# The one-hot compare of a graph convolution reads its row of node numbers from PSUM instead of SBUF

### What does this kernel compute?

```python
def _L1_gnn_ref(x, edge_index, edge_attr, Wf, bf, Ws, bs, bn_gamma, bn_beta, ln_gamma, ln_beta):
    n = x.shape[0]
    src, dst = (edge_index[0], edge_index[1])
    z = jnp.concatenate([x[dst], x[src], edge_attr], axis=-1)
    msg = jax.nn.sigmoid(z @ Wf.T + bf) * jax.nn.softplus(z @ Ws.T + bs)
    agg = jax.ops.segment_sum(msg, dst, num_segments=n)
    ...   # batch norm, residual, layer norm, relu
    return h + x
edge_index = jnp.stack([src, dst])
x = _layernorm(x + _L0_gnn_ref(x, edge_index, L0_gnn_Wl, L0_gnn_bl, L0_gnn_Wr), axis=-1)
x = _layernorm(x + _L1_gnn_ref(x, edge_index, edge_attr_16, ...), axis=-1)
```

### What was edited?

The row of numbers is put into bank 5 of PSUM once, by a TensorE product with the identity, before the convolution begins, and the compare of the convolution reads it from there. Bank 5 held the second of two buffers for the transposed one-hots; one buffer, in bank 4, is left. So a group's transposes wait until ScalarE has copied those of the group before (`oh_copied` starts at 2, so `j + 2` asks for j copies).

```diff
-        ps_ohT = ps[:, 4:6, :].rearrange("p g (t f) -> p g t f", t=G)
+        ps_ohT = ps[:, 4, :].rearrange("p (t f) -> p t f", t=G)
+        iota_conv = ps[:, 5, 0:P]
...
+            pe.wait_ge(s["x1_copied"], NCH * 2 + 1)
+            te.matmul(iota_conv, lhsT=ident[:, :], rhs=iota[:, :], start=True, stop=True).then_inc(s["iota_put"], 1)
...
                 if ok(j):
                     pe.wait_ge(s["oh1"], j + 1)
-                    pe.wait_ge(s["oh_copied"], j + 1)
+                    pe.wait_ge(s["oh_copied"], j + 2)
                     for t in range(G):
-                        last = te.transpose(ps_ohT[:, slot % 2, t, :], oh[:, slot, t, :], ident[:, :])
+                        last = te.transpose(ps_ohT[:, t, :], oh[:, slot, t, :], ident[:, :])
                     last.then_inc(s["oh_tr"], 1)
...
-                    sc.copy(ohT[:, slot % 2, :, :], ps_ohT[:, slot % 2, :, :]).then_inc(s["oh_copied"], 1)
+                    sc.copy(ohT[:, slot % 2, :, :], ps_ohT).then_inc(s["oh_copied"], 1)
...
+            dve.wait_ge(s["iota_put"], 2)
...
-                    v.tensor_tensor(oh[:, slot, :, :], iota[:, :].unsqueeze(1).to_broadcast([P, G, P]),
+                    v.tensor_tensor(oh[:, slot, :, :], iota_conv.unsqueeze(1).to_broadcast([P, G, P]),
                                     dlo[:, bass.ds(j * G, G)].unsqueeze(2).to_broadcast([P, G, P]), ALU.is_equal)\
                         .then_inc(s["oh1"], 1)
```

### What did one profiled run look like?

The page is one execution under the profiler, slowest core; times in us unless marked ns, Lnnn a source line. Parts: engine busy times, 40 slices in busy tenths (PEclk is TensorE's granted clock), DMA queues, the critical chain, the costliest instruction groups (busy, mean ns, idle before and its releaser), DMA issues.

```text
span 4566.0 us, 58105 instructions
## 1 busy us (share of the span) xinstructions
PE 2466.7 (54%) x11759; PEld 2016.3 (44%) x11760; DVE 1972.1 (43%) x4275; ACT 1123.2 (25%) x2180; POOL 3231.5 (71%) x3248
## 2 busy tenths in 40 slices
PE   4444445455444444555444445556777777777760
PEld 3334444454334444444333344445555555555530
DVE  3122222224122222225233332225677777777758
ACT  1000000001000000001000000002677777777743
POOL 3777777775777777774777777772577777777744
PEclk7555555556555555556555555567999999999985
DMA  6222222222222222222333332221444444444420
GB/s 196 53 52 53 52 53 52 53 53 65 53 52 53 52 53 52 53 53 74 99 109 107 113 92 52 53 52 51 115 116 117 117 118 116 117 116 116 116 55 28
DMA packets 292199, 359.74 MB, mean 79 GB/s; under 512 B 174421, under 2 KB 222958, under 8 KB 291887
## 3 DMA queue, kind: packets, MB, share of 16 engines
q0 software_dynamic: 115728, 264.72, 21.9%
q1 hardware_dynamic: 174096, 90.83, 6.9%
q10 hardware_dynamic: 2352, 3.95, 0.3%
HBM read 314.20 MB, written 52.19 MB: 80 GB/s over the span
## 4 chain that ended last, share of the span: by engine, by line
POOL 56%; issue 32%; DMA 4%; PE 3%; DVE 3%; ACT 1%; POOLq 1%; ACTq 0%; DVEq 0%; SPq 0%
POOL gath L477 41%; POOL gath L496 15%; DMA gath<-y_dram,idx 2%; PE ps L637 1%; PE ps L660 1%; DMA y_dram<-work 1%; ACT work L845 0%; DMA pq<-in_dstT 0%; PE ps L608 0%; POOLq L474 0%; PE ps L724 0%; PE ps L730 0%; DVE work L1424 0%; DVE work L1421 0%; DMA gath<-q_dram,idx 0%
## 5 line engine op out<-in xcount | busy, mean ns | idle before, releaser
L477 POOL DMA_INDIRECT gath<-y_dram,idx x2352 | 2235.4, 950 | 853.6 <-issue 838.8
L608 PE MATMUL ps<-gath,work 128*128 x5952 | 1409.4, 418 | 1581.0 <-ACTq L795 1439.4
L608 PEld LDWEIGHTS ps<-gath,work 128*128 128x128 f32 x5952 | 1248.0, 313 | 1742.6 <-issue 1742.5
L1170 DVE TENSOR_TENSOR acc<-acc,ps 128x129 f32 x744 | 215.8, 290 | 2182.6 <-PE ps L608 2129.3
L496 POOL DMA_INDIRECT gath<-q_dram,idx x832 | 913.6, 1098 | 267.6 <-issue 253.2
L792 ACT COPY idx<-srcT_sb 128x4 int32 (+1 forms) x579 | 112.0, 193 | 2796.7 <-DMA gath<-y_dram,idx 2229.6
L1153 DVE SCALAR_TENSOR_TENSOR work<-ps,w_of,dstT_sb 128x512 f32<-128x512 f32 x753 | 560.0, 744 | 2.3 <-issue 2.3
L688 PE MATMUL ps<-pq,work 128*128 x1664 | 490.7, 397 | 76.4 <-DVE work L1355 42.4
L1355 DVE TENSOR_TENSOR work<-ps,gath 128x1024 f32<-128x1024 f32 x208 | 254.8, 1225 | 254.0 <-DMA gath<-q_dram,idx 125.2
L688 PEld LDWEIGHTS ps<-pq,work 128*128 128x128 f32 x1664 | 254.1, 193 | 175.8 <-issue 100.0
L893 ACT ACTIVATE work<-work 128x1024 f32<-128x1024 f32 x208 | 220.0, 1058 | 288.6 <-DVE work L1355 288.0
(11 more groups left out here) (206 smaller groups left out, 1415.9 us busy)
## 6 DMA issues: line engine op xcount, KB each, us to landing
gath<-y_dram,idx POOLq DMA_INDIRECT x2352, 2.5
ea_sb<-ea_parts SPq DMA_DIRECT2D x832, 32.0 KB
ea_parts<-pq SPq DMA_DIRECT2D x128, 196.0 KB, 2.6
gath<-q_dram,idx POOLq DMA_INDIRECT x832
y_dram<-work SPq DMA_DIRECT2D x21, 448.0 KB, 3.0
eaT_sorted<-in_eaT SPq DMA_DIRECT2D x2, 3136.0 KB, 20.0
pq<-eaT_sorted SPq DMA_DIRECT2D x16, 392.0 KB
q_dram<-work SPq DMA_DIRECT2D x7, 896.0 KB, 4.1
```

What stands on the lines that cost most here:

```text
L477: pool.indirect_dma_start(msg[:, u, 0:F], None, y_dram, bass.IndirectOffsetOnAxis(ap=idx[:, u:u + 1], axis=0)).then_inc(s_quad[q], 16)
L608: last = te.matmul(ps[:, i % OHS, 0:FA], lhsT=oh4[:, i % OHS, u, :], rhs=gath[:, bass.ds(places[i] + u * FA, FA)], start=u == 0, stop=u == ...
```

### How fast was the old version?

| what | before |
|---|---|
| time, median of 3 (lowest to highest) | 4564.14 us (4562.15 to 4565.51) |
| the profiled execution's own time, and its span | 4567.77 us, 4566.0 us |
| stretch of the convolution's steady part, 3600 to 3900 us: POOL busy | 235.05 us of 300 (214 instructions) |
| the same stretch: DVE busy | 235.42 us of 300 |
| the same stretch: PE busy, granted clock | 222.12 us of 300, 1.00 |
| the same stretch: ACT busy | 221.15 us of 300 |
| chain of work that ended last: share of gathers of line 496 | 15% |
| the same chain: POOL in all, "issue" | 56%, 32% |
| line 1374 over the whole run | x208, 142.8 us, mean 687 ns |

### What was expected?

The prediction took GpSimd's gathers to bound the convolution, with the max-and-add still holding the fourth gather. Freeing the compare and the small terms summed to about zero, 4563 us; it predicted 4562 us, range 4536 to 4570.

### Faster or slower?

| | before | after |
|---|---|---|
| median of 10 runs (lowest to highest) | 4565.65 us (4561.58 to 4568.11) | 4530.28 us (4516.56 to 4554.18) |
| the profiled execution, its span | 4567.77 us, 4566.0 us | 4545.83 us, 4544.1 us |

The spread is as telling as the median: ten runs of before lie within 6.5 us, ten runs of after within 37.6 us.

The account below looks back on a forecast made before the run.

Parts of the forecast that it names:

- GpSimd sets the pace of the convolution: In the convolution, GpSimd's gathers follow each other with 0.30 us of issue and wait almost for nothing else.
- a gather of 0.95 us is held: VectorE instructions with all inputs in SBUF hold gathers at their start; stretching adds 0.59 us per group, some 5.6 us in all.
- The compare cost the same from PSUM: Small term for the convolution's compare: 686 ns from PSUM against 0.68 us before.
- the single buffer's wait: Small term: TensorE already waits in the same step for the copy that the single buffer now asks for.
- the extra product: Small term: the added TensorE product costs under 1 us once.
- freeing it gives nothing back: The compare begins when the fourth gather is already under way, so no longer holding gathers there gains about zero.
- the period stays: The max-and-add still holds the fourth gather to the same end, its landing releasing line 1355 about 1.9 us later.
- The rival that was named: Compare, not max-and-add, holds the fourth gather's end: about 0.11 us saved in each of 208 groups, 4541 us; faster 0.31.

### Why was the prediction wrong?

**The main cause.** The kernel became 0.75% faster (ratio 0.9925, 0.9905 to 0.9946) because a gather that starts inside the compare is no longer held by it. With the compare's row put back in SBUF, and everything else of the change left in, the kernel took 4566.41 us, ratio 0.9999 (0.9989 to 1.0008) to the kernel before.

**What held.** GpSimd sets the pace of the convolution, and a gather of 0.95 us is held when it starts inside a VectorE instruction whose inputs both lie in SBUF; it then ends some 0.82 us after that instruction. In the usual rhythm of 5.6 us per group the fourth gather is held by the max-and-add and the first by the product, and the compare, which comes between, holds neither. This was right of that rhythm: the fourth gather of the kernel after still ends 0.82 us behind the max-and-add. The compare cost the same from PSUM (685 ns), the single buffer's wait cost nothing, and the extra product did not show.

**The step that failed.** The prediction said of the compare that "freeing it gives nothing back" and that "the period stays", about zero in all. It took one step in the middle of the loop, in which no gather starts inside the compare, and made it stand for all 208 groups. But the 5.6 us rhythm is one of two. When four gathers are free a group takes 4 x (0.95 + 0.30) = 5.0 us.

At the start of the loop the slow rhythm has not set in. In the kernel before the compare holds the first gather of the seventh group (1.20 us), the max-and-add then holds that group's fourth (1.21 us), and the slow rhythm stays. In the kernel after no gather is held by the compare, and 25 of the first 34 groups take 5.0 to 5.2 us. That is 14.5 of the 18.7 us between the two profiled loops. With the row back in SBUF and the rest of the change in place, the gain at the start was gone: 3 of 207 groups were under 5.3 us.

The other 4.2 us fall behind the start, where the slow rhythm slips: now and then the gathers' landing is late enough that VectorE's max-and-add comes after the fourth gather's start. That gather is free, the next first gather starts 0.3 us earlier, and this start lies inside the compare. With the row in SBUF the compare stretched it by 0.14 us, to 1.09 us, in one slip and by as much or more in four others of six, and the slow rhythm was back: 4 groups of 207 ran under 5.3 us. With the row in PSUM it stayed at 0.94 or 0.95 us in all four slips, and a single group of 5.0 us follows: there are 7 such groups in the loop's last 173, and 32 groups of 207 under 5.3 us in the whole profiled execution. Over the whole loop 15 gathers started inside the compare in before and all were held; in after 37 did and none was.

The wide spread, 37.6 us (4516.56 to 4554.18) where before had 6.5 us, comes with the compare's source too, since the kernel with the row back in SBUF had 7.0 us. That the number of fast groups differs so much from one execution to the next fits this, but only one execution of after has a trace, so it is not shown. The late landing is read from the traces and not tested by a run: VectorE's addition of the gathered rows began 1.96 us (the median) after the end of the group's fourth gather, and 2.24 us or more in the group before each of these slips, six in before and four in after (in the slow rhythm of before it reached 2.29 us without a slip, too).

**The rival that was named** had the time nearer (4541 us) for a wrong reason. It let the compare hold the end of the fourth gather. The kernel after refutes that, since its fourth gathers are still stretched in the slow rhythm, to 1.1 to 1.5 us. That 4541 us lies nearer to the measured 4530.28 us than 4562 us does is luck.

**What the rhythm hangs on.** Three kernels read the row of numbers in place of a real operand, so they compute something else and show times only. With the max-and-add also reading PSUM the kernel took 4453.08 us and nearly every group 5.0 to 5.2 us. With that and the compare in SBUF again it took 4488.05 us. With the compare and the product from PSUM it took 4466.66 us. So each hold counts by the gathers that start inside it, and which do so depends on the other holds. Over 207 distances 5.0 us make 1035 us, and the profiled execution of the fastest of them (4447.80 us) spent 1043.8 us from its first group to its last: next to nothing is left there. The change took 35 us of the 113 us between 4566 and 4453 us; whether the real operands of the max-and-add could lie in PSUM was not tried.

### What carries over to other kernels?

Where GpSimd issues indirect DMAs back to back and sets the pace, a VectorE instruction with two SBUF inputs can hold the gathers that start inside it (here each of 128x512 fp32 did). Count those gathers, and where a bank can be had try one input from PSUM, even for an instruction that holds no gather in the steps you happen to look at. When two engines run in a coupled rhythm, read the timeline over the whole loop, its start and the rare odd steps too: groups of a different length show that another rhythm exists, and a change may act only there. A spread that grows while the median falls can be a sign of switching between rhythms.

### What did the runs show of the hardware?

- Whether a gather is held depends on where it starts. Those that started at least 0.06 us inside a VectorE instruction of 128x512 fp32 with both inputs in SBUF, and 0.15 us before its end, all ended 0.80 to 0.85 us after that instruction's end (400 gathers in the kernel before, 337 in the kernel after). The 205 gathers of before that began ahead of such an instruction and outside any other, and ran on beside it, took 0.94 to 0.96 us as if alone.
- The hold the other way is tiny. In the kernels before and after, VectorE's instructions of this kind that began within 0.02 us of a gather's start took 0.70 to 0.75 us where they take 0.69 us, and the 95 that began 0.04 to 0.10 us after it took 0.68 or 0.69 us. The Trainium skill, SBUF — State Buffer, section "Summary: rules for kernel authors", says that with two SBUF inputs beside a GpSimd instruction that reads SBUF the second to issue is blocked until the first has finished. The measured rows differ from it where the gather is the first: VectorE did not wait for the 0.95 us of the gather.
- A VectorE operand moved from SBUF to PSUM cost nothing at this size, 128x512 in fp32: 685 against 687 ns for the compare.
